# Three layer-norm normalizations moved from VectorE to ScalarE in a fused embedding, mLSTM and mixture-of-experts kernel

**Profile.** The page is one execution under the profiler, slowest core; times in us unless marked ns, Lnnn a source line. Parts: engine busy times, 40 slices in busy tenths (PEclk is TensorE's granted clock), DMA queues, the critical chain, the costliest instruction groups (busy, mean ns, idle before and its releaser), DMA issues.

```text
span 2337.5 us, 46633 instructions
## 1 busy us (share of the span) xinstructions
PE 2099.5 (90%) x14243; PEld 1394.1 (60%) x14243; DVE 1725.3 (74%) x4723; ACT 956.9 (41%) x2561; POOL 1046.8 (45%) x1166
## 2 busy tenths in 40 slices
PE   3579999999999999999999999999999999999986
PEld 2456656665665666566666666566666656665553
DVE  3456777777777778778777777877787887777754
ACT  0344444443344444344444434444434444443321
POOL 2443554445454434545444545543454554344311
PEclk8579999999999999999999999999999999999998
DMA  3112222211222221122222122222112222211211
GB/s 94 33 33 69 78 76 72 74 55 38 78 78 74 69 70 60 42 79 77 75 69 66 41 65 79 76 70 75 56 43 73 79 75 68 78 53 35 73 49 52
DMA packets 66524, 151.68 MB, mean 65 GB/s; under 512 B 12136, under 2 KB 46704, under 8 KB 62064
## 3 DMA queue, kind: packets, MB, share of 16 engines
q1 hardware_dynamic: 62192, 140.23, 18.9%
q0 software_dynamic: 4096, 8.40, 1.4%
HBM read 122.38 MB, written 26.21 MB: 64 GB/s over the span
## 4 chain that ended last, share of the span: by engine, by line
PE 61%; DVE 16%; issue 8%; DMA 5%; SPq 4%; ACT 2%; POOL 2%; DVEq 0%; POOLq 0%; ACTq 0%
PE Y L1267 9%; PE Y L1283 6%; PE X L269 6%; PE X L271 5%; PE X L270 5%; PE X L1227 5%; PE Y L1255 5%; DMA W<-gd 4%; PE X L1186 4%; DVE z L1038 3%; PE Y L1256 3%; SPq L370 3%; PE X L1176 3%; PE X L1167 2%; PE X L1161 2%
## 5 line engine op out<-in xcount | busy, mean ns | idle before, releaser
L1008 DVE SCALAR_TENSOR_TENSOR hid<-Y,be1n,gb 128x512 f32<-128x512 f32 x512 | 367.0, 744 | 123.2 <-PE Y L1256 110.7
L608 ACT ACTIVATE W<-W,acol 128x64 f32<-128x64 f32 x1024 | 258.0, 335 | 431.3 <-POOL W L494 431.3
L1267 PE MATMUL Y<-hid,we 128*64 128x512 f32 x1024 | 290.6, 649 | 91.3 <-DVE hid L1008 91.3
L1255 PE MATMUL Y<-conth,we 128*128 128x512 f32 x512 | 251.9, 492 | 20.2 <-issue 14.7
L494 POOL TENSOR_TENSOR W<-W,future 128x512 f32<-128x512 f32 x128 | 167.5, 1320 | 156.5 <-DMA W<-gd 156.5
L1283 PE MATMUL Y<-decw,hid 128*128 128x256 f32 x1024 | 234.5, 382 | 1.5 <-ACT hid L651 1.5
L507 POOL TENSOR_TENSOR cbd<-cst,blockmask 128x264 f32<-128x264 f32 x224 | 192.2, 863 | 58.5 <-PE X L1176 29.1
L1256 PE MATMUL Y<-contl,we 128*128 128x512 f32 x512 | 212.8, 416 | 0.0
L1283 PEld LDWEIGHTS Y<-decw,hid 128*128 128x128 f32 x1024 | 189.6, 190 | 26.7 <-ACT hid L651 2.5
L1186 PEld LDWEIGHTS X<-vh,W 128*64 128x64 f32 x4096 | 161.8, 142 | 73.1 <-issue 53.8
L1255 PEld LDWEIGHTS Y<-conth,we 128*128 128x128 f32 x512 | 103.4, 202 | 141.6 <-DVE hid L1008 70.4
(11 more groups left out here) (239 smaller groups left out, 4815.8 us busy)
## 6 DMA issues: line engine op xcount, KB each, us to landing
gb<-gs SPq DMA_DIRECT2D x32, 2048.0 KB, 7.1
W<-gd SPq DMA_DIRECT2D x128, 256.0 KB, 3.9
out<-z SPq DMA_DIRECT2D x32, 512.0 KB, 3.0
gdec<-dec SPq DMA_DIRECT2D x128, 64.0 KB
decT<-gdec SPq DMA_DIRECT2D x32, 256.0 KB, 3.1
e<-in_emb,idxs POOLq DMA_INDIRECT x128
W<-in_we SPq DMA_DIRECT2D x2, 512.0 KB
gb<-in_wall SPq DMA_DIRECT2D x1, 784.0 KB
```

The source lines that it names most:

```text
L608: ins = act.activation(W[:, c, h * L:(h + 1) * L], W[:, c, h * L:(h + 1) * L], ACT.Exp, bias=acol[:, c, h:h + 1], scale=-1.0)
L1008: dve.scalar_tensor_tensor(out=hid[:, ch % 4, :], in0=Y[ch % 2][:], scalar=be1n[:, ch:ch + 1], in1=gb[:, ch // 2, :], op0=ALU.max, op1=ALU ...
L1255: mm(Y[ch % 2][:], w, conth[:], start=True, stop=False)
L1267: mm(Y[2][x:x + M, :], we2[:, ch, :], hid[:, ch % 4, :], start=ch == 1, stop=j == NCH // 2 - 1).then_inc(w2_t.sem, 1)
```

**Starting point.**

- time, median of 3 runs: 2337.2 us (2336.33 to 2341.32)
- profiled execution, its own time: 2339.31 us
- its span: 2337.5 us
- TensorE matmul busy: 2099.5 us, 90%
- VectorE busy: 1725.3 us, 74%
- ScalarE busy: 956.9 us, 41%
- GpSimd busy: 1046.8 us, 45%
- granted TensorE clock, mean: 0.953
- matmuls of line 1267 waiting for `hid` of line 1008: 91.3 us in 42 waits, longest 4.3 us

**Computes.**

```python
h = tok_ref(...)                                     # embedding rows @ proj.T * scale
h = h + attn_ref(_layernorm(h), ...)                 # mLSTM, 8 heads
h = h + ffn_ref(_layernorm(h), ...)                  # top-2 of 8 experts
# at the end of attn_ref:
mu = jnp.mean(h, axis=-1, keepdims=True)
var = jnp.mean((h - mu) ** 2, axis=-1, keepdims=True)
h_norm = (h - mu) * jax.lax.rsqrt(var + EPS) * ln_w + ln_b      # EPS = 1e-6
h_out = jax.nn.sigmoid(o_preact) * h_norm
y = h_out @ Wout.T
# at the end of ffn_ref:
decoded = jax.nn.sigmoid(spikes_moe @ dec_W + dec_b)
return _layernorm(decoded, ln_g, ln_b)                          # eps = 1e-5
```

**Modification.** The three normalizations become ScalarE activations of the kind Identity, with scale `rs` and bias `nm = -mean * rs`. VectorE computes the negative mean beside the variance, GpSimd multiplies it by `rs` after its power. The epsilons are added as a tensor from a constant tile. The factor one half inside the output gate's tanh goes into the gate's weights, once at the start, and the per-batch tile `rsh` is gone. All five step lists are rewritten. Counts of semaphores are raised to match and are left out here; the same edit as for `t_st`/`t_xn` is made to `c_hm`/`c_norm` and `l_st`/`l_norm`.

```diff
             "pe": order(
-                "x_exp0 x_exp1 t_y0 x_exp2 x_exp3 c_us0 x_sec0 x_exp4 x_exp5 t_y1 x_exp6 x_sec1 x_sec2 x_exp7 x_exp8 "
-                "c_us1 x_exp9 x_exp10 c_int0 c_head0 c_head1 c_head2 c_head3 c_head4 c_head5 x_sec3 c_head6 c_head7 "
-                "c_us2 x_exp11 x_exp12 c_int1 c_head8 c_head9 c_head10 c_head11 c_head12 c_head13 c_head14 c_head15 "
-                "c_us3 c_int2 c_head16 c_head17 c_head18 c_head19 c_head20 c_head21 x_sec4 c_head22 x_sec5 c_head23 "
-                "x_exp13 t_xnT c_int3 c_head24 c_head25 c_head26 c_head27 c_head28 c_head29 c_head30 c_head31 h_eT "
-                "x_exp14 f_enc0 h_proj0 f_enc1 h_proj1 f_enc2 f_enc3 x_exp15 h_proj2 f_s2c h_proj3 x_sec6 f_route "
-                "x_sec7 f_logit h_q x_c2s0 x_c2s1 x_c2s2 x_c2s3 f_gT h_gates x_dec0 h_carry h_k c_hoT h_back x_dec1 "
-                "h_ex h_sg"),
+                "x_exp0 x_exp1 t_y0 x_exp2 x_exp3 c_us0 x_sec0 x_sec1 x_exp4 x_exp5 c_us1 x_exp6 x_exp7 c_int0 "
+                "c_head0 c_head1 x_sec2 c_us2 x_exp8 x_exp9 t_y1 x_exp10 x_exp11 c_us3 c_head2 c_head3 c_head4 "
+                "c_head5 c_head6 c_head7 x_sec3 c_int1 c_head8 c_head9 c_head10 c_head11 c_head12 c_head13 c_head14 "
+                "c_head15 x_sec4 c_int2 c_head16 c_head17 c_head18 c_head19 c_head20 c_head21 x_sec5 c_head22 "
+                "c_head23 h_eT x_exp12 t_xnT c_int3 c_head24 c_head25 c_head26 c_head27 c_head28 c_head29 c_head30 "
+                "c_head31 x_exp13 x_exp14 f_enc0 h_proj0 f_enc1 h_proj1 f_enc2 f_enc3 x_exp15 h_proj2 f_s2c h_proj3 "
+                "x_sec6 f_route x_sec7 f_logit h_q x_c2s0 x_c2s1 x_c2s2 x_c2s3 h_gates f_gT x_dec0 h_carry h_k c_hoT "
+                "h_back x_dec1 h_ex h_sg"),
             "dve": order(
-                "x_exp0 x_exp1 l_st c_u0 c_u1 x_exp2 x_exp3 x_exp4 l_norm x_exp5 x_exp6 c_p0 x_exp7 x_exp8 c_u2 c_p1 "
-                "c_u3 l_sum x_exp9 x_exp10 t_y0 t_y1 c_u4 c_p2 c_u5 t_st c_u6 x_exp11 t_xn c_p3 x_exp12 t_xnT0 t_xnT1 "
-                "x_exp13 h_eT c_den h_proj0 h_proj1 c_hm x_exp14 x_exp15 h_proj2 f_s2c h_st h_proj3 x_out f_top "
-                "f_gate h_fi h_q f_gT h_F c_norm h_m h_dcin h_G h_ex x_dec0 c_hoT0 x_dec1 c_hoT1"),
+                "x_exp0 x_exp1 l_st x_exp2 x_exp3 c_p0 c_u0 c_u1 x_exp4 x_exp5 c_p1 x_exp6 c_u2 c_u3 x_exp7 c_u4 c_u5 "
+                "c_p2 x_exp8 x_exp9 l_sum t_y0 t_y1 c_u6 t_st x_exp10 x_exp11 c_p3 x_exp12 t_xnT0 t_xnT1 h_eT c_den "
+                "x_exp13 h_proj0 h_proj1 x_exp14 x_exp15 c_hm h_proj2 f_s2c h_proj3 h_st x_out f_top h_fi f_gate f_gT "
+                "h_F h_q h_m h_dcin h_G h_ex x_dec0 c_hoT0 c_hoT1 x_dec1"),
             "act": order(
-                "c_exp0 c_exp1 c_exp2 c_num0 c_exp3 c_num1 c_num2 t_xnT0 t_xnT1 h_eT c_num3 h_proj0 f_enc0 f_enc1 "
-                "f_enc2 f_enc3 h_proj1 h_proj2 h_proj3 f_route x_out x_c2s0 f_top x_c2s1 x_c2s2 x_c2s3 h_gates h_qbd0 "
-                "h_og h_k h_qbd1 h_qbd2 c_hoT0 h_dc c_hoT1 x_dec0 h_dec h_ex h_qbd3 x_dec1 h_sg"),
+                "c_exp0 c_exp1 l_norm c_exp2 c_num0 c_exp3 c_num1 t_xn h_eT c_num2 t_xnT0 t_xnT1 c_num3 f_enc0 "
+                "h_proj0 f_enc1 f_enc2 f_enc3 h_proj1 h_proj2 h_proj3 f_route x_out c_norm f_top x_c2s0 x_c2s1 x_c2s2 "
+                "x_c2s3 h_gates h_qbd0 h_qbd1 h_og h_k h_dec c_hoT0 h_dc c_hoT1 x_dec0 h_qbd2 h_ex h_qbd3 x_dec1 h_sg"),
             "pool": order(
-                "c_mask0 l_st c_bd1 c_mask1 c_qd c_bd2 l_gain c_mask2 c_mask3 c_bd3 c_bd4 c_bd5 c_bd6 t_st c_bd7 "
-                "g_rows c_norm h_st h_vh h_wv"),
+                "c_mask0 c_mask1 c_mask2 l_st c_bd1 c_qd l_gain c_bd2 c_mask3 c_bd3 c_bd4 c_bd5 c_bd6 t_st c_bd7 "
+                "c_norm h_st g_rows h_vh h_wv"),
             "sync": order(
-                "c_gw0 c_dr c_gw1 l_store f_gs f_gates h_gd h_dw"),
+                "c_dr c_gw0 c_gw1 f_gs f_gates l_store h_dw h_gd"),
...
 # GpSimd
             def t_st(b, u, half):
-                pool.wait_ge(st3.sem, st3.at(b, 3))
+                pool.wait_ge(st3.sem, st3.at(b, 4))
                 pool.wait_ge(xn_ok.sem, xn_ok.at(b, 0))
                 pool.tensor_tensor(rs3[:], vareps3[:], mhalf[:], ALU.pow).then_inc(rs3_ok.sem, 1)
+                pool.wait_ge(rs3_ok.sem, rs3_ok.at(b, 1))
+                pool.tensor_tensor(nm3[:], nmu3[:], rs3[:], ALU.mult).then_inc(rs3_ok.sem, 1)
...
 # ScalarE
             def h_og(b, u, half):
-                act.wait_ge(fi_ok.sem, fi_ok.at(b, 1))
+                act.wait_ge(rs_ok.sem, rs_ok.at(b, 1))
                 act.wait_ge(kg_ok.sem, kg_ok.at(b, 4))
                 for c in range(NT):
-                    ins = act.activation(kg[:, c, 0:D], kg[:, c, 0:D], ACT.Tanh, scale=rsh[:, c:c + 1])
+                    ins = act.activation(kg[:, c, 0:D], kg[:, c, 0:D], ACT.Tanh, scale=rs[:, u, c:c + 1])
                 ins.then_inc(sg_ok.sem, 1)
...
+            def t_xn(b, u, half):
+                act.wait_ge(rs3_ok.sem, rs3_ok.at(b, 2))
+                act.wait_ge(hoT_t.sem, hoT_t.at(b, 2))
+                for c in range(NT):
+                    ins = act.activation(hm[:, c, :], h2[:, u, c, :], ACT.Identity, bias=nm3[:, c:c + 1], scale=rs3[:, c:c + 1])
+                ins.then_inc(xn_ok.sem, 1)
...
 # VectorE, at the start
+            dve.tensor_scalar(wall[:, :, CO - CV:CF - CV], wall[:, :, CO - CV:CF - CV], 0.5, None, ALU.mult).then_inc(prep, 1)
...
 # VectorE, per batch
             def h_fi(b, u, half):
                 dve.wait_ge(rs_ok.sem, rs_ok.at(b, 1))
-                dve.wait_ge(sg_ok.sem, sg_ok.at(b, 0))
-                dve.tensor_scalar(rsh[:], rs[:, u], 0.5, None, ALU.mult).then_inc(fi_ok.sem, 1)
...
             def t_st(b, u, half):
...
-                dve.tensor_scalar(vareps3[:], mv3[:, :, 1], 1e-5, None, ALU.add).then_inc(st3.sem, 1)
-
-            def t_xn(b, u, half):
-                dve.wait_ge(rs3_ok.sem, rs3_ok.at(b, 1))
-                dve.wait_ge(hoT_t.sem, hoT_t.at(b, 2))
-                for c in range(NT):
-                    ins = dve.tensor_scalar(hm[:, c, :], h2[:, u, c, :], mv3[:, c, 0:1], rs3[:, c:c + 1],
-                                            ALU.subtract, ALU.mult)
-                ins.then_inc(xn_ok.sem, 1)
+                dve.wait_ge(rs3_ok.sem, rs3_ok.at(b, 0))
+                dve.tensor_tensor(vareps3[:], mv3[:, :, 1], eps[:, 0], ALU.add).then_inc(st3.sem, 1)
+                dve.scalar_tensor_tensor(out=nmu3[:], in0=mv3[:, :, 0], scalar=-2.0, in1=mv3[:, :, 0],
+                                         op0=ALU.mult, op1=ALU.add).then_inc(st3.sem, 1)
```

More of the change, by code:

```diff
@@ L154, in tower @@
         rs = sb("rs", [P, 2, NT])
-        rsh = sb("rsh", [P, NT])
+        eps = sb("eps", [P, 3, NT])
         fi = sb("fi", [P, 2, NT, NH])
@@ L188, in tower @@
         vareps2 = sb("vareps2", [P, NT])
+        nmu2 = sb("nmu2", [P, NT])
+        nm2 = sb("nm2", [P, NT])
         rs2 = sb("rs2", [P, NT])
@@ L191, in tower @@
         vareps3 = sb("vareps3", [P, NT])
+        nmu3 = sb("nmu3", [P, NT])
+        nm3 = sb("nm3", [P, NT])
         rs3 = sb("rs3", [P, NT])
@@ L213, in tower @@
         vareps4 = sb("vareps4", [P, NT])
+        nmu4 = sb("nmu4", [P, NT])
+        nm4 = sb("nm4", [P, NT])
         rs4 = sb("rs4", [P, NT])
@@ L239, in tower @@
         hv_t, kg_t, hv_ok, kg_ok = per("hv_t", 4), per("kg_t", 4), per("hv_ok", 4), per("kg_ok", 4)
-        st1, rs_ok, fi_ok, fiT_t, fi8_ok = per("st1", 3), per("rs_ok", 1), per("fi_ok", 2), per("fiT_t", 1), per("fi8_ok", 1)
+        st1, rs_ok, fi_ok, fiT_t, fi8_ok = per("st1", 3), per("rs_ok", 1), per("fi_ok", 1), per("fiT_t", 1), per("fi8_ok", 1)
         scan, dc_ok, exT_t, exs_ok = per("scan", 16), per("dc_ok", 1), per("exT_t", 1), per("exs_ok", 1)
@@ L248, in tower @@
         num_ok, cst_ok, cbd_ok = per("num_ok", 4), per("cst_ok", 7), per("cbd_ok", 7)
-        nrm, rs2_ok, hn_ok, ho_ok = per("nrm", 10), per("rs2_ok", 1), per("hn_ok", 1), per("ho_ok", 2)
+        nrm, rs2_ok, hn_ok, ho_ok = per("nrm", 11), per("rs2_ok", 2), per("hn_ok", 1), per("ho_ok", 2)
         hoT_t, hwT_ok = per("hoT_t", 2), per("hwT_ok", 2)
-        y_t, h2_ok, st3, rs3_ok, xn_ok = per("y_t", 2), per("h2_ok", 2), per("st3", 3), per("rs3_ok", 1), per("xn_ok", 1)
+        y_t, h2_ok, st3, rs3_ok, xn_ok = per("y_t", 2), per("h2_ok", 2), per("st3", 4), per("rs3_ok", 2), per("xn_ok", 1)
         xnT_t, xnTa, xnTd = per("xnT_t", 2), per("xnTa", 2), per("xnTd", 2)
@@ L258, in tower @@
         c2s_t, c2s_ok, dec_t, z_ok, tt_ok = per("c2s_t", 4), per("c2s_ok", 4), per("dec_t", 2), per("z_ok", 2), per("tt_ok", 2)
-        st4, rs4_ok, tn_ok, gg_ok, out_ok = per("st4", 3), per("rs4_ok", 1), per("tn_ok", 1), per("gg_ok", 2), per("out_ok", 1)
+        st4, rs4_ok, tn_ok, gg_ok, out_ok = per("st4", 4), per("rs4_ok", 2), per("tn_ok", 1), per("gg_ok", 2), per("out_ok", 1)
         stored = [sem(f"stored{u}") for u in range(2)]
@@ L419, in tower @@
         LOADED = 16 * (NLOADS + 4)
-        PREPARED = 35
```

(73 more changed lines are left out.)

**Estimate beforehand.** The prediction took TensorE to bound the kernel. Keeping about 1.6 us of the 2.49 us wait per batch gives 32 x 1.6 = 51 us, so 2337 - 51 = 2286 us, range 2240 to 2335 us.

**After the run.** New time over old: 1.0397, so slower.

| | before | after |
|---|---|---|
| median (lowest to highest), 4 runs each | 2336.76 us (2334.02 to 2341.32) | 2429.99 us (2427.27 to 2432.69) |
| ratio, 95% interval | | 1.0397 [1.0376, 1.0418] |
| span of the profiled execution | 2337.5 us | 2430.9 us |
| TensorE without a matmul (span less busy) | 238.0 us | 320.6 us |
| VectorE busy | 1725.3 us | 1504.7 us |

An execution can fall in a slower state, and times and ratios here are taken over the fast ones: of the ten runs with the norms alone moved two were slow, and the median is 2353.4 us without them and 2356.1 us with them.

A forecast was written before the change was run, and what follows sets the result against it.

The forecast's parts named there:

- TensorE sets the pace: Whole kernel: in 70 us from mid-run TensorE is busy 65.13 us, leaving 4.87 us without a matmul.
- VectorE was to lose 222.1 us: The three normalizations leave VectorE: 123.7 + 54.5 + 43.9 = 222.1 us in all, or 6.9 us per batch.
- ScalarE was to gain twelve instructions of 491 ns a batch: ScalarE takes over the normalizations: about 5.9 us per batch, on an engine busy 41% of the span.
- 1.6 us of the 2.49 us wait behind the last norm counted as kept in each batch: Expert matmul's wait behind VectorE's last layer norm: ceiling 32 x 2.49 = 80 us, of which 32 x 1.6 = 51 us gained.
- its reason for keeping only a part: Second attention chunk, put where the norm was, waits for decay weights to arrive, be masked and exponentiated; about 1.6 of 2.49 us kept.
- whose work it put off the path: GpSimd's three small added products: a fraction of a microsecond each and mostly off the path.
- the rival: SyncE's stores: four decay-row writes ahead of the gate store delay the decay weights; about 2357 us; slower given 0.13.
- the 2.5 us of the norm: In the slower case, each batch still gains 2.5 us from the last norm leaving VectorE.
- the slip of 3.1 us: Decay weights slide by all 3.13 us of the four decay-row writes and TensorE waits it out, losing 3.1 us a batch.

**Why the prediction was wrong.**

The forecast was 2286 us, and the kernel took 2429.99 us against 2336.76 us, 1.0397 [1.0376, 1.0418].

**The main cause is SyncE's rewritten list.** With that list as it was and everything else of the change kept, the kernel took 2336.6 us, 0.9994 [0.9975, 1.0014] of the kernel before. Two changes of order do it:

- *The decay rows go ahead of the gate rows.* Their four writes leave ahead of the gate store, and their read-back ahead of the first read of the decay weights; the two swaps were not run apart. With only the output store put back into its old place, so that they stand alone, the kernel took 2438.4 us. The decay weights are read back from what the gate store wrote, so they were there 2.9 us a batch later (median of 25 batches, 13.20 against 10.34 us from the gate rows to the first mask) than with the old list, and TensorE waited 123.0 us at the next attention chunk in place of 41.7 us.
- *The output store leaves behind the 2 MB gate broadcast.* With only this order left of the new list the kernel took 2394.3 us, and the kernel before with this order alone 2497.9 us in place of 2338.4 us. The finished output now stands in the queue for a median of 37.2 us, until the experts' gates are there, in place of 0.3 us; then the store takes a median of 9.5 us to land where it had taken 3.0 us, and the decoder's next write into the same buffer waits 164.4 us for it.

In the changed kernel both are there and overlap: the late store holds TensorE before the first expert matmul (135.6 us), and meanwhile the decay weights arrive, so that only 24.5 us of the wait at the next attention chunk are left.

**What was right.** TensorE sets the pace. VectorE was to lose 222.1 us and lost 220.6 us (1725.3 to 1504.7); ScalarE was to gain twelve instructions of 491 ns a batch, 5.9 us; they took 590 ns each, 7.1 us by the same count, or 6.2 us of busy time, since they overlap.

**Step that failed: 1.6 us of the 2.49 us wait behind the last norm counted as kept in each batch.** Nothing was kept. With the whole change but SyncE's list the kernel took 2336.6 us, and TensorE stood idle for 245.3 us against 238.0 us before. Its waits for the expert activations did fall, from 94.9 to 29.9 us, but 84.7 us came up at the next two places: 41.7 us behind the decay weights, which the prediction gave as its reason for keeping only a part, and 43.0 us behind GpSimd, whose work it put off the path. That is 2.6 us a batch where 0.9 us was allowed. In 21 of the 22 waits put at GpSimd, TensorE starts 0.1 us after GpSimd's product for the attention (`qd`); this is read from the trace, and no run removed it.

With the norms on ScalarE and no other change of order the kernel took 2353.4 us, 1.0064 [1.0031, 1.0097]. GpSimd was close behind the norm there too: from the arrival of the decay weights it works without a gap at masks, powers, blocks, and the last norm's gain and bias (read in the last of the kernels named next). With VectorE free, VectorE waited for that gain and bias (95.3 us in 31 waits, in a copy without a loop, 2367.2 us); with the waiting step moved two places later TensorE waited for GpSimd's block itself, 104.2 us in 29 waits, and the time stayed at 2366.3 us against 2367.2 us. That the wait moved to GpSimd is shown. Why this copy (2367.2 us) is slower than the kernel before without a loop (2313.1 us) is shown only in part: of 68.3 us between their profiled spans, 62.9 us are matmul busy time (2151.8 against 2088.9) at a mean granted clock of 0.920 against 0.958. What keeps the clock low for longer there was not isolated.

**Step that failed: the rival was priced with a gain that did not exist.** The prediction did name the writes of the decay rows ahead of the gate store as its strongest way to be slower, but set the 2.5 us of the norm against the slip of 3.1 us and came to 2357 us (the sum as written gives 2356). Without that credit the same terms give 2337 + 32 x 3.1 = 2436 us. That this lies next to the 2438.4 us measured for this order alone is partly chance: the slip was 2.9 us a batch in the median against the same kernel with the old list, and 1.3 us against the kernel before (11.93 us from the gate rows to the first mask); TensorE's idle time grew by 68.5 us over the old list, 2.1 us a batch, and 32.4 us more came as matmul time at a mean clock of 0.928 against 0.948.

**Step that was missing: the store.** The diff moves the output store from ahead of the gate copy to behind the gate broadcast. The prediction says nothing of it. In its old place the store had some 43 us (median) until the next write into its buffer; behind the broadcast that write was due 4.6 us after the store left in the batch read (1179.25 to 1183.88 us), and the store took 9.5 us in the median.

**What to carry to other kernels.**

When a diff rewrites an engine's order of work, go through the queue that issues the transfers entry by entry: for each store, when its data is ready and what the entries now ahead of it wait for, which engine writes that buffer next, and what large transfer now goes first. A wait that a change removes is worth only the distance to the next wait in the same stretch, so look at which other engine works there without a gap; here GpSimd left no room, although it is busy only 45% of the span. When two delays overlap, undoing one can show nothing (2438.4 us with the store put back, 2430.0 us without), and the square of four runs is needed.

**What the runs showed of the hardware.**

- A 512 KB store issued 0.58 us behind a 2 MB broadcast on the same queue lands in a median of 9.5 us; issued some 38 us ahead of it, as in the kernel before, in 3.0 us. The broadcast itself lands in 8.4 us in place of 7.1 us. The Trainium skill, page "DMA: Bandwidth & Descriptors", section "Queues, rings and completion order", says that descriptors are consumed in ring order on each DMA engine; the trace is in line with that, as the store lands after the broadcast, but the same section says that completion need not follow that order, so the landings alone do not show it.
- Writing the kernel before out without its loop of 13 turns gives 2313.1 us, 0.9899 [0.9860, 0.9938]. In the norms-only kernel with the loop VectorE had 12 pauses of 4.9 to 5.9 us, at 12 of the 13 turns, that the profile puts down to no other engine. The Trainium skill, page "Runtime: NRT & Kernel Launch", section "Instruction fetch mechanics", says that a taken branch whose target is not at hand makes the engine wait for a fetch of its instructions. The traces agree in direction; which fetch each pause waited for they do not show.
- A ScalarE activation of 128x256 with both scale and bias taken from tiles took 590 ns, one with the scale alone 493 ns in the same kernel. The Trainium skill, page "ScalarE: Activation LUTs", section "What ACT_TABLE_LOAD costs", puts about 93 ns on each such operand; the difference here is 97 ns, between an Identity and a tanh.
- After a pause TensorE can come back at the lower of its two clock levels (0.50, which is 1.2 GHz of 2.4). In the norms-only kernel without a loop it did, in these two of the windows of 4 us that follow the wait of 3.18 us (the columns are us, then busy us and count of PE, PEld, DVE, ACT and POOL, the granted clock, the DMA share and GB/s):

```profile
1111.00:1115.00 4.00, 3.80 (x26) 2.51 (x27) 4.00 (x10) 2.67 (x11) 3.24 (x5) 0.50 0.38 131
1115.00:1119.00 4.00, 4.00 (x50) 2.77 (x48) 2.33 (x11) 1.76 (x4) 2.35 (x5) 0.50 0.02 6
```

  In the kernel before, the wait of 2.49 us in the same place left the clock at 1.00; in the kernel before written out without its loop a wait of 3.64 us there was followed by 0.57 over 4 us.
